# Eight of sixteen sequences transposed in memory and scaled on the chip, with projection weights centred

## The diff under test

Sequences 8 to 15 ("far") also come from memory already transposed, as xT, with the columns in the order of the row tiles. For them there is no normalising pass, no transpose on TensorE and no copy out by ScalarE. VectorE multiplies the transposed sequence by its reciprocal deviations instead (scale_xT), which have to lie along the free axis in every partition: GpSimd forms them for two sequences at a time, one DMA writes them to a row in memory and a second spreads this row over all partitions. The mean is not taken from the far sequences; instead VectorE and ScalarE take the mean of each row from Wq, Wk and Wv at the start (centre_weights), for all sequences. Statistics of far sequences are taken eight steps ahead rather than six. The three weights come in one transfer and the three biases in another. The bias row is now multiplied after the first projection and copied by itself. The casts of the feed-forward weights lie after steps 3, 5 and 7 rather than ahead of steps 1, 2 and 3, their preparation on VectorE at the end of its steps rather than ahead of the score maxima's subtraction, and phase A is written out without a loop.

```diff
+            def spread_rstd(b):
+                q = (b - NEAR) // GB
+                sp.wait_ge(rstd_far_ready, q + 1)
+                sp.dma_start(rstd_rows[q], rstd_far[:, pair_tiles(b)]).then_inc(rstd_stored, 16)
+                sp.wait_ge(rstd_stored, (q + 1) * 16)
+                if q >= 2:
+                    sp.wait_ge(xnT_scaled, (q - 1) * GB)
+                sp.dma_start(rstd_bc[:, q % 2], rstd_rows[q].rearrange("p t -> (p t)").unsqueeze(0).to_broadcast([D, GB * S])
+                             ).then_inc(rstd_bc_loaded[q % 2], 16)
...
             load_x(0)
-            sp.dma_start(w_raw[:, 1, :], wk_in).then_inc(wqkv_loaded, 16)
-            load_x(1)
-            load_column(bq_col, bq_in, bq_loaded)
-            load_column(bk_col, bk_in, bk_loaded)
-            load_x(2)
-            load_column(bv_col, bv_in, bv_loaded)
-            for n in range(3, len(X_LOADS)):
+            sp.dma_start(b_raw[:], bqkv_in).then_inc(bqkv_loaded, 16)
+            for n in range(1, len(X_LOADS)):
                 load_x(n)
             sp.dma_start(wguT_int[:], wguT_in).then_inc(wgu_loaded, 16)
+            for n in range(len(XT_LOADS)):
+                load_xT(n)
             sp.dma_start(wdT_int[:], wdT_in).then_inc(wd_loaded, 16)
+            for b in range(NEAR, NB, GB):
+                spread_rstd(b)
...
+            def far_pair(b):
+                if b % GB or not is_far(b):
+                    return
+                q, at = (b - NEAR) // GB, pair_tiles(b)
+                pool.wait_ge(mv_far_ready, q + 1)
+                nc.gpsimd.tensor_tensor(var_far[:, at], mv_far[:, at, 1], eps_col[:], ALU.add).then_inc(var_far_ready, 1)
+                pool.wait_ge(var_far_ready, q + 1)
+                nc.gpsimd.tensor_tensor(rstd_far[:, at], var_far[:, at], minus_half[:, 0:GB * J], ALU.pow).then_inc(rstd_far_ready, 1)
+                nc.gpsimd.tensor_tensor(neg_mean[:, b * J:(b + GB) * J], mv_far[:, at, 0], minus_one[:], ALU.mult)
...
+                if i in (3, 5):
                     pool.wait_ge(wgu_loaded, 16)
-                    nc.gpsimd.tensor_copy(wguT[0][:, i - 1], wguT_int[:, i - 1]).then_inc(w_hi, 1)
-                if i == 3:
+                    nc.gpsimd.tensor_copy(wguT[0][:, i // 5], wguT_int[:, i // 5]).then_inc(w_hi, 1)
+                if i == 7:
                     pool.wait_ge(wd_loaded, 16)
                     nc.gpsimd.tensor_copy(wdT_f[:], wdT_int[:]).then_inc(wd_cast, 1)
...
-            act.dma_start(w_raw[:, 0, :], wq_in).then_inc(wqkv_loaded, 16)
-            act.dma_start(w_raw[:, 2, :], wv_in).then_inc(wqkv_loaded, 16)
+            act.dma_start(w_raw[:], wqkv_in).then_inc(wqkv_loaded, 16)
             act.wait_ge(const_ready, 10)
             nc.scalar.activation(table_load[:, 0:1], minus_half[:, 0:1], ACT.Exp)
-            act.wait_ge(bq_loaded, 16)
-            nc.scalar.activation(bq_scaled[:], bq_col[:], ACT.Copy, scale=QK_SCALE).then_inc(bias_scaled, 1)
-            act.wait_ge(bk_loaded, 16)
-            nc.scalar.activation(bk_scaled[:], bk_col[:], ACT.Copy, scale=QK_SCALE).then_inc(bias_scaled, 1)
+            act.wait_ge(bqkv_loaded, 16)
+            nc.scalar.activation(w_cen[:, 1, D:D + 1], b_raw[:, 1:2], ACT.Copy, scale=QK_SCALE).then_inc(bias_scaled, 1)
+            nc.scalar.activation(bq_scaled[:], b_raw[:, 0:1], ACT.Copy, scale=QK_SCALE).then_inc(bias_scaled, 1)
+            act.wait_ge(wqkv_loaded, 16)
+            act.wait_ge(w_mean_ready, 1)
+            nc.scalar.activation(w_cen[:, 2, 0:D], w_raw[:, 2], ACT.Identity, bias=w_neg_mean[:, 2:3]).then_inc(w_v_centred, 1)
...
-            nc.scalar.activation(wqk_bias[:], bank_s[:, 0:D + 1], ACT.Copy).then_inc(wqk_ready, 1)
+            nc.scalar.activation(wqk_bias[:], bank_s[:, 0:D + 2], ACT.Copy).then_inc(wqk_ready, 1)
+            nc.scalar.activation(wcv_bias[:, 0, 0:1], bank_s[:, D:D + 1], ACT.Copy).then_inc(wcv_ready, 1)
...
+            def stats_far(b, tiles_of_step=range(J)):
+                if not is_far(b):
+                    return
+                for n, (lo, hi) in enumerate(X_LOADS):
+                    if b == lo:
+                        dve.wait_ge(x_loaded[n], 16)
+                if b >= NEAR + GB and 0 in tiles_of_step:
+                    dve.wait_ge(mv_far_ready, (b - NEAR) // GB)
+                for j in tiles_of_step:
+                    last = nc.vector.bn_stats(st_far[:, b % 2, j], x_sb[:, bass.ds(b * J + j, 1), :])
+                if J - 1 in tiles_of_step:
+                    last.then_inc(st_far_done, 1)
+            def means_far(b):
+                if b % GB or not is_far(b):
+                    return
+                dve.wait_ge(st_far_done, b - NEAR + GB)
+                for n in range(GB):
+                    for j in range(J):
+                        last = nc.vector.bn_aggr(mv_far[:, (b + n - NEAR) * J + j], st_far[:, n, j])
+                last.then_inc(mv_far_ready, 1)
...
+            def scale_xT(b, u):
+                if not is_far(b):
+                    return
+                for n, (lo, hi) in enumerate(XT_LOADS):
+                    if isinstance(b, int) and b == lo:
+                        dve.wait_ge(xT_loaded[n], 16)
+                q, n = divmod(b - NEAR, GB)
+                dve.wait_ge(rstd_bc_loaded[q % 2], (q // 2 + 1) * 16)
+                dve.wait_ge(s_ps, b - 1)
+                nc.vector.tensor_tensor(xnT[:, u].rearrange("d (j p) -> d j p", j=J),
+                                        xT_sb[:, b - NEAR].rearrange("d (j p) -> d j p", j=J),
+                                        rstd_bc[:, q % 2].rearrange("d (p n j) -> d n j p", n=GB, j=J)[:, n],
+                                        ALU.mult).then_inc(xnT_scaled, 1)
...
-                if runs(i + 5, NB):
+                if i + 5 < NEAR:
                     dve.wait_ge(neg_mean_ready, i + 4)
                     dve.wait_ge(st1_done, i + 6)
                 cv_out(i + 1, 1 - u)
                 means1(i + 5, 1 - u)
                 residual1(i - 2, u)
                 row_maxima(i + 1, 1 - u)
-                ffn_weight_parts(i)
-                normalise1(i + 4, u, range(0, 1))
+                if i + 4 < NEAR:
+                    normalise1(i + 4, u, range(0, 1))
+                else:
+                    stats_far(i + 8, range(0, 1))
                 score_maxima(i + 1, 1 - u)
-                normalise1(i + 4, u, range(1, J))
+                if i + 4 < NEAR:
+                    normalise1(i + 4, u, range(1, J))
+                else:
+                    stats_far(i + 8, range(1, J))
                 exponent_bias(i + 1, 1 - u)
                 stats1(i + 6, u)
+                if i + 4 < NEAR:
+                    stats_far(i + 8)
+                scale_xT(i + 3, 1 - u)
+                means_far(i + 7)
+                ffn_weight_parts(i)
                 ffn_weight_scalars(i)
...
+            def centre_weights():
+                dve.wait_ge(wqkv_loaded, 16)
+                nc.vector.tensor_reduce(w_sum[:], w_raw[:], AX.X, ALU.add).then_inc(w_summed, 1)
+                dve.wait_ge(w_summed, 1)
+                nc.vector.tensor_scalar(w_neg_mean[:], w_sum[:], -1.0 / D, None, ALU.mult).then_inc(w_mean_ready, 1)
+                dve.wait_ge(w_mean_ready, 1)
+                nc.vector.tensor_tensor(w_cen[:, 0:2, 0:D], w_raw[:, 0:2], w_neg_mean[:, 0:2].unsqueeze(2).to_broadcast([P, 2, D]),
+                                        ALU.add).then_inc(w_qk_centred, 1)
...
+                dve.wait_ge(mv1_ready, 1)
+                dve.wait_ge(const_ready, 10)
+                nc.vector.tensor_scalar(var_all[:, 0, LN1], mv1[:, 0, :, 1], EPS, None, ALU.add).then_inc(means_ready, 1)
+                centre_weights()
                 normalise1(0, 0)
                 stats1(1, 1)
...
-                nc.vector.tensor_copy(wcv_bias[:], bank_v[:, 0:2 * (D + 1)].rearrange("p (n d) -> p n d", n=2)).then_inc(wcv_ready, 1)
+                nc.vector.tensor_copy(wcv_bias[:, 0, 1:D + 1], bank_v[:, 0:D]).then_inc(wcv_ready, 1)
                 normalise1(1, 1)
                 stats1(3, 1)
-                dve.wait_ge(wcv_ready, 1)
+                dve.wait_ge(row_bias_ps, 1)
+                nc.vector.tensor_copy(wcv_bias[:, 1], bank_o[1][:, 0:D + 1]).then_inc(row_bias_ready, 1)
+                dve.wait_ge(row_bias_ready, 1)
...
-                pe.wait_ge(wqkv_loaded, 48)
-                wq, wk, wv = (w_raw[:, n, :] for n in range(3))
-                nc.tensor.matmul(bank_s[:, 0:D], wq, wk, start=True, stop=True)
-                nc.tensor.matmul(bank_v[:, 1:D + 1], wv, centre[:], start=True, stop=True)
+                wq, wk, wv = (w_cen[:, n, 0:D] for n in range(3))
+                pe.wait_ge(bias_scaled, 2)
+                pe.wait_ge(w_qk_centred, 1)
+                nc.tensor.matmul(bank_s[:, 0:D + 1], wq, w_cen[:, 1], start=True, stop=True)
+                nc.tensor.matmul(bank_s[:, D + 1:D + 2], wk, bq_scaled[:], start=True, stop=True).then_inc(wqk_ps, 1)
```

(116 more changed lines are left out.)

34 lines of the change are left out of this document (20 added, 14 removed).

## What the kernel has to compute

```
def _layernorm(x, eps=1e-05):
    m = jnp.mean(x, axis=-1, keepdims=True)
    v = jnp.var(x, axis=-1, keepdims=True)
    return (x - m) / jnp.sqrt(v + eps)

def _L0_attn_ref(x, Wq, bq, Wk, bk, Wv, bv):
    Q = einsum('bsd,ed->bse', x, Wq) + bq      # K and V alike
    scores = einsum('bse,bte->bst', Q, K) * D ** -0.5
    return einsum('bst,bte->bse', softmax(scores), V)

def _L0_ffn_ref(x, w_gate, w_up, w_down):      # each weight times 1/127
    h = silu(x @ w_gate.T) * (x @ w_up.T)
    return h @ w_down.T

x = x + _layernorm(_L0_attn_ref(_layernorm(x)))
x = x + _layernorm(_L0_ffn_ref(_layernorm(x)))
```

## Where the time went without the edit

| | |
|---|---|
| time, median of 3 runs | 118.74 us (118.55 to 118.89) |
| the profiled execution's own time | 118.21 us |
| its span in the trace | 116.4 us |
| granted TensorE clock, mean | 0.991 |
| TensorE busy | 107.5 us (92%) |
| VectorE busy | 86.4 us (74%) |
| ScalarE busy | 83.0 us (71%) |
| GpSimd busy | 54.2 us (47%) |
| bytes read from memory | 2.89 MB |

### Profiler output for the unedited kernel

The page is one execution under the profiler, slowest core; times in us unless marked ns, Lnnn a source line. Parts: engine busy times, 40 slices in busy tenths (PEclk is TensorE's granted clock), DMA queues, the critical chain, the costliest instruction groups (busy, mean ns, idle before and its releaser), DMA issues.

```text
span 116.4 us, 2789 instructions
## 1 busy us (share of the span) xinstructions
PE 107.5 (92%) x732; PEld 96.7 (83%) x732; DVE 86.4 (74%) x301; ACT 83.0 (71%) x311; POOL 54.2 (47%) x125
## 2 busy tenths in 40 slices
PE   4899999999999999998988999999999999999920
PEld 4887999999999979977968869898989898989910
DVE  0499878888887998866897588677969695928460
ACT  4235697999999799899879998946464655555420
POOL 4373866456566636455535048952112121214450
PEclk9999999999999999999999999999999999999996
DMA  3699100000000000000000000002020202020422
GB/s 96 175 292 365 63 8 0 0 3 3 0 0 0 6 0 3 0 0 0 8 0 0 0 0 0 0 6 93 0 90 0 90 0 90 3 96 0 141 75 66
DMA packets 5662, 5.16 MB, mean 44 GB/s; under 512 B 784, under 2 KB 5520, under 8 KB 5648
## 3 DMA queue, kind: packets, MB, share of 16 engines
q1 hardware_dynamic: 5360, 4.85, 13.0%
q10 hardware_dynamic: 288, 0.13, 0.4%
HBM read 2.89 MB, written 2.10 MB: 43 GB/s over the span
## 4 chain that ended last, share of the span: by engine, by line
PE 71%; DVE 10%; ACT 5%; issue 4%; POOL 3%; DMA 2%; POOLq 0%; DVEq 0%; ACTq 0%
PE bank_o L934 11%; PE bank_o L982 8%; PE bank_p L982 8%; PE bank_q L966 5%; PE bank_v L966 5%; PE bank_s L966 5%; PE bank_k L966 5%; PE bank_p L923 5%; PE bank_v L897 4%; PE bank_q L891 4%; PE bank_k L910 3%; PE bank_s L910 3%; PE bank_t L953 3%; PE bank_t L880 3%; DVE neg_part L647 2%
## 5 line engine op out<-in xcount | busy, mean ns | idle before, releaser
L365 POOL TENSOR_TENSOR rstd_all<-var_all,minus_half 128x6 f32<-128x6 f32 (+1 forms) x24 | 28.3, 1180 | 3.9 <-ACT square_o L427 2.6
L934 PE MATMUL bank_o<-cv,pT 128*128 128x129 f32 x128 | 17.1, 276 | 0.5 <-ACT pT L465 0.5
L934 PEld LDWEIGHTS bank_o<-cv,pT 128*128 128x128 f32 x128 | 15.6, 191 | 1.0 <-ACT pT L465 0.9
L381 POOL TENSOR_TENSOR ve_y<-ms_y,eps_col 128x4 f32<-128x4 f32 (+1 forms) x8 | 1.6, 200 | 24.3 <-ACT square_y L513 24.2
L673 DVE TENSOR_TENSOR cv<-bank_v,wcv_bias 128x258 f32<-128x258 f32 x16 | 6.8, 425 | 8.2 <-PE bank_o L934 8.0
L438 ACT ACTIVATE square_x<-x_sb,neg_mean 128x128 f32<-128x128 f32 (+1 forms) x32 | 12.6, 406 | 0.3 <-DVE x_sb L682 0.3
L731 DVE SCALAR_TENSOR_TENSOR hid<-silu_g,bank_k 128x512 f32<-128x512 f32 x12 | 8.2, 685 | 5.7 <-ACT silu_g L503 5.5
L347 POOL TENSOR_TENSOR var_all<-ssq_x,d_eps_col 128x2 f32<-128x2 f32 x16 | 3.2, 200 | 19.6 <-ACT square_x L438 19.6
L982 PEld LDWEIGHTS bank_o<-wdT,hid 128*128 128x128 f32 x96 | 11.6, 192 | 0.3
L982 PE MATMUL bank_o<-wdT,hid 128*128 128x128 f32 x96 | 11.8, 275 | 0.0
L731 DVE SCALAR_TENSOR_TENSOR hid<-silu_g,bank_s 128x512 f32<-128x512 f32 x12 | 8.2, 683 | 4.5 <-ACT silu_g L503 4.2
(11 more groups left out here) (111 smaller groups left out, 284.7 us busy)
## 6 DMA issues: line engine op xcount, KB each, us to landing
x_sb<-in_L_attn_x SPq DMA_DIRECT2D x3, 512.0 KB, 6.1
out_x<-y_out SPq DMA_DIRECT2D x6, 256.0 KB, 2.1
wguT_int<-in_L_ffn_w_gate_upT SPq DMA_DIRECT2D x1, 384.0 KB, 7.4
out_x<-y_out SPq DMA_DIRECT2D x3, 128.0 KB, 1.7
x_sb<-in_L_attn_x SPq DMA_DIRECT2D x2, 128.0 KB, 2.6
x_sb<-in_L_attn_x SPq DMA_DIRECT2D x1, 256.0 KB, 2.9
wdT_int<-in_L_ffn_w_downT SPq DMA_DIRECT2D x1, 192.0 KB, 7.3
out_x<-y_out SPq DMA_DIRECT2D x2, 64.0 KB, 2.8
```

Source lines behind the costliest of these rows:

```text
L365: nc.gpsimd.tensor_tensor(rstd, var, minus_half[:, 0:var.shape[1]], ALU.pow).then_inc(rstd_ready, 1)
L934: last = nc.tensor.matmul(bank_o[u][:, j * (D + 1):(j + 1) * (D + 1)], pT[:, u, t, j * P:(j + 1) * P], cv[:, u, t, 1:D + 2], start=(t == 0 ...
```

## Timing with the edit

The edit saved 1.7% of the run time.

| | before | after |
|---|---|---|
| median of 10 executions each | 118.82 us (118.53 to 120.45) | 117.93 us (116.17 to 119.60) |
| ratio, 95% interval | | 0.983 [0.978, 0.988] |
| the profiled execution's own time | 118.21 us | 116.42 us |
| its span in the trace | 116.4 us | 114.6 us |
| granted TensorE clock, mean | 0.991 | 0.999 |

The ratio leaves out executions that lie over 1.5% above the fastest of their kernel, and times 118.82 it gives 116.8 us, while the median of all ten is 117.93 us. Six of the ten executions after lie at 117.84 us or above; of the ten before, two lie apart from the rest, at 120.36 and 120.45 us. The wider spread after is part of the change's effect, and two of the experiments are about it.

A forecast was written before the change was run, and what follows sets the result against it. It took TensorE to bound the attention phase and summed 118.74 - 1.76 (transposes) - 0.8 (waits) + 0.6 (start and crowded first steps) = 116.8 us, 8 times in 10 between 115.3 and 118.4 us.

The forecast's parts named there:

- TensorE saves 8 x 0.22 = 1.76 us: Attention phase: transposes of 0.22 us ahead of eight attends go away from TensorE's chain, saving 1.76 us.
- Half of the 1.6 us of waits come back: Twelve attention steps, 3.44 us each against 3.30, lose 1.6 us to waits; 0.8 us of it was expected back.
- The reason given first, ScalarE's copies: Attention steps: ScalarE's copy of the transposed sequence stands on the chain, 0.27 us in one place, and goes for eight sequences.
- The other reason, the moved weight preparation: Attention steps: the weight parts move behind the exponent bias; with the copies gone, 0.8 us of waits expected back together.
- The product with the deviations costs about 0.43 us: VectorE, far sequences: one product over 256 elements replaces two normalising passes (0.60 us together), costing about 0.43 us.
- The spread of the deviations is not waited for: Attention phase: the spread has some three steps, about 10 us, between value and use, so no wait was expected.
- The start costs 0.3 us for the centring: Start: centring adds 1.1 to 1.2 us to VectorE, idle there for 1.18 us; normalising pass and first transposes queue: plus 0.3 us.
- The crowded steps 0 and 1 cost 0.3 us: Steps 0 and 1: two sequences of statistics are brought forward to where VectorE is nearly full, plus 0.3 us.
- After the attention phase nothing changes and the gain reaches the end whole: Behind the attention phase: no change, so the whole gain should reach the kernel's end.
- The way named to the slower side: Late weights cost the start and first steps 2 us; steps bound by the scores-to-exponentials loop give back 1 us: 119.7 us.

## Afterwards

### Why the prediction was right, and where it was not

It forecast 116.8 us, within 115.3 to 118.4 us, and faster with a chance of 0.80. The ratio 0.983 gives 116.8 us; the median of all ten executions is 117.93 us, inside the range too. That 116.8 us was hit to the tenth is luck: the errors cancel. The attention steps were forecast to gain 2.3 us net and gained 2.94; the start was forecast to lose 0.3 us and lost 0.88; the part behind lost 0.26 us, where nothing was forecast.

The main cause of the gain is the stretch of attention steps, which got 2.94 us shorter (49.03 to 46.09 us from the first attend, the product with the values, to that of sequence 14). Its largest part is TensorE's time for the transposes that are gone. With the transposes of the eight far sequences put back on TensorE, and nothing else, the stretch took 47.39 us: 1.30 us. With ScalarE's copies and the waits of the kernel before put back as well it took 48.26 us, and the chain of waits puts these 0.87 us down to the last transposes, which wait for VectorE's maximum of the feed-forward weights' low parts. The rest, 0.77 us, was not undone by a run. It is near what the place of the weight preparation is worth in the kernel before: with the preparation at the end of VectorE's steps, and nothing else changed, that kernel took 48.12 us for the stretch instead of 49.03.

- TensorE saves 8 x 0.22 = 1.76 us: right in mechanism, too large. The steps went from 3.30 to 3.15 us, as the attend behind the removed transposes takes 0.97 us of the chain instead of 0.89; putting the transposes back gave 1.30 us.
- Half of the 1.6 us of waits come back: too small, nearly all of it came back. The reason given first, ScalarE's copies, is not borne out. With the copies put back, and the weight preparation late, the steps up to the attend of sequence 11 took 36.27 us, against 36.42 without them. The other reason, the moved weight preparation, was right for 0.7 us in the kernel before: with the preparation early those steps took 36.96 us, with it late 36.22. The remaining 0.9 us or so are the last transposes' wait for a result in their bank, which no step of the forecast named. The 0.7 us have more than one cure: with the preparation put back early in the changed kernel, the stretch stayed at 46.08 us. In the kernel before a copy of ScalarE stands on the chain behind an exponent bias that VectorE's work had made late; whether the copies cost something there, with the preparation early, no run shows.
- The product with the deviations costs about 0.43 us: it took 0.63, and 0.42 when it read them densely. This did not lengthen anything, as TensorE ends those steps at the same time (46.09 us either way).
- The spread of the deviations is not waited for: right. Its second transfer landed 4.1 us after issue in the median, and VectorE never waited for it.
- The start costs 0.3 us for the centring: the term missed its cause. The pass over x starts 2.00 us after x lands, 1.96 before, and the first projection starts 0.39 us later than before (7.54 us against 7.15), less than x is late; so centring costs next to nothing. What costs is x landing 0.49 us later, as the transfer of 192 KB of weights runs beside it (with the weights issued behind x it took 2.12 us instead of 2.93), and about 0.4 us behind it: the bias row is now multiplied after the first projection and copied by itself, and VectorE's addition of it to cv starts at 9.47 us instead of 8.49. That last part was read from the traces, not tried alone.
- The crowded steps 0 and 1 cost 0.3 us: they cost nothing, as the second attend follows the first by 3.29 us (3.30 before).
- After the attention phase nothing changes and the gain reaches the end whole: 0.26 us of it did not (53.79 us from the attend of sequence 14 to the end before, 54.05 after). The steps behind it take the same to 0.1 us up to the last output; the other 0.2 us lie behind the last output's computation, and the same part took 53.9 to 54.5 us in the other seven traces. The cause stays open.
- What no step had: centring ahead of TensorE's first product leaves TensorE idle for 0.94 us, where before the warm-up ran into the products without a gap, and in many executions its products then run at about half speed until 11 or 13 us. Of five traces with a gap of 0.93 to 1.05 us four show this, and their first attend begins at 15.74 to 17.29 us instead of 14.46; of the four traces without such a gap (two of them of kernels without the centring) none does. An estimate from these starts, 1.3 to 2.8 us on top of 116.2 to 116.9 us, covers the six slower executions (117.84 to 119.60 us); this is why the median of all executions is 117.93 us and not 116.8. With the idle time filled by more transposes six executions lay within 116.15 and 117.12 us, and with the gap cut to 0.18 us by the order of two transfers four lay within 116.17 and 116.61 us. Of the ten executions of the changed kernel six lie above all of these; if each of those ten had had the same chance of 0.6 to lie there, none would have come up once in ten thousand times (0.4 to the tenth). The way named to the slower side had the start as its place and 2 us as its size, but late weights as its cause; the weights were not late.

### What to carry to other kernels

A step bound by one engine gets shorter by less than the instructions removed from it (here 0.15 of 0.22 us), so read the price from the pace of steps that lack them. When work is put between a warm-up and the first real product, lengthen the warm-up or move transfers so that TensorE is not idle there: four executions with a gap of 0.18 us had a median 1.6 us below that of the ten of the changed kernel, whose trace shows 0.94 us, at the same best time. Two fixes of the same wait do not add up: the late weight preparation gained 0.9 us alone in the kernel before and nothing in the changed one.

### What the runs showed of the hardware

- TensorE's clock at the start differs between executions of one kernel. Behind a gap of 0.93 to 0.95 us the products ran at the upper level in one trace (0.46 us for the first pair) and took nearly twice as long in two others (0.77 us), until about 13 us. In two more, with gaps of 1.03 to 1.05 and 0.51 us, the first pair took 0.46 us and the granted clock then fell to 0.50, the level of 1.2 GHz, until about 11 us. The warm-up transposes took 0.42 to 0.48 us each in the kernel after, and four of the same kind put in behind them, at 6.9 us, took 0.27 us each; so by its durations the warm-up ran at the lower level. The Trainium skill, "TensorE: Matmul & The Clock Gate", Part 1, says that the default state of the clock is the throttled one and that activity releases it, and that the point of change varies between runs. The traces agree: slow transposes first, faster ones behind them, and starts of one kind of kernel that differ by up to 2.8 us.
- The profile's granted clock read 1.00 for all of the first 13 us in the traces where the first pair took 0.77 us, and also during the warm-up, so durations of one kind of product have to be compared too.
- A float32 product over 256 elements took 0.42 us with all inputs dense and 0.63 us with one input read every 16 bytes. The Trainium skill, "SBUF — State Buffer", in a note under "Door 1: The DMA port swizzle", has lines of 16 bytes in this memory and a penalty for each access that goes to a new one. Here each read of a spread deviation goes to another line than the read ahead of it, and the trace agrees, with 0.2 us for 256 of them.
- A load of 128 KB took 2.12 us when only a transfer of 1.5 KB went out with it on the other queue, 2.44 with two of 64 KB there, and 2.78 to 2.97 us with one of 192 KB there.
- Not explained: of the 35 executions of the kernel before that ran beside the changed kernel and the experiments seven took 120.25 to 120.66 us, the others at most 119.40. No trace of such an execution was taken.
